# Relation table of a two-layer graph network: all PSUM copies of a tile on ScalarE, VectorE left to the sort, a wait for each bank

**Trace summary.** The page is one execution under the profiler, slowest core; times in us unless marked ns, Lnnn a source line. Parts: engine busy times, 40 slices in busy tenths (PEclk is TensorE's granted clock), DMA queues, the critical chain, the costliest instruction groups (busy, mean ns, idle before and its releaser), DMA issues. The chain is left out here.

```text
span 8089.4 us, 88233 instructions
## 1 busy us (share of the span) xinstructions
PE 5599.6 (69%) x25066; PEld 3817.4 (47%) x25066; DVE 5255.2 (65%) x11856; ACT 1837.1 (23%) x4464; POOL 3461.3 (43%) x3440
## 2 busy tenths in 40 slices
PE   5877774555455555338878788888899999950991
PEld 2445652333334443224634343444777777740661
DVE  5557777888888877664377566666666666661333
ACT  0333332222223322122222100000222222210220
POOL 0000006777777777500000255555666677615005
PEclk8998886777777777679899799999899999965996
DMA  4100004444455555400022222222233333332123
GB/s 144 41 24 1 1 3 119 123 123 125 123 127 132 133 130 130 97 23 0 6 101 110 97 71 70 71 73 74 85 92 90 91 96 96 90 72 78 60 64 106
DMA packets 310170, 665.84 MB, mean 82 GB/s; under 512 B 77964, under 2 KB 173950, under 8 KB 302701
## 3 DMA queue, kind: packets, MB, share of 16 engines
q0 software_dynamic: 180352, 455.22, 22.3%
q1 hardware_dynamic: 129367, 205.30, 7.5%
HBM read 546.51 MB, written 113.55 MB: 82 GB/s over the span
## 5 line engine op out<-in xcount | busy, mean ns | idle before, releaser
L2039 POOL DMA_INDIRECT ag_rows<-table,row_src x1612 | 1584.5, 983 | 2139.6 <-POOLq L2836 1174.2
L1121 POOL DMA_INDIRECT at_rows<-table,row_dst x1612 | 1634.9, 1014 | 491.0 <-issue 448.6
L1287 PE MATMUL at_p_a<-at_rows,at_hot 128*125 128x264 f32 x3224 | 1141.2, 513 | 993.3 <-issue 973.4
L1287 PEld LDWEIGHTS at_p_a<-at_rows,at_hot 128*125 128x125 f32 x3224 | 710.7, 246 | 1181.7 <-issue 1041.2
L1250 DVE TENSOR_TENSOR acc<-acc,at_p_a 125x264 f32 x1612 | 687.0, 426 | 244.1 <-PE at_p_a L1287 101.1
L2399 PE MATMUL mo_p_e<-ag_rows,ag_hot 128*125 128x256 f32 x2192 | 651.6, 423 | 274.3 <-DVE acc L2244 240.7
L2244 DVE TENSOR_TENSOR acc<-acc,mo_p_e 125x256 f32 x1096 | 459.2, 419 | 498.6 <-PE mo_p_e L2399 306.6
L2399 PEld LDWEIGHTS mo_p_e<-ag_rows,ag_hot 128*125 128x125 f32 x2192 | 391.5, 199 | 489.5 <-DVE acc L2244 385.3
L2148 DVE TENSOR_TENSOR mo_prod<-mo_far,mo_twice 125x256 f32<-125x256 f32 x1600 | 580.1, 419 | 51.2 <-issue 44.7
L1073 POOL PARTITION_ALL_REDUCE sb_top<-sb_top x1 | 0.4, 397 | 1217.8 <-DVE sb_top L1044 1217.8
L1237 DVE TENSOR_TENSOR at_rows<-at_rows 128x1024 f32<-128x1024 f32 x496 | 496.6, 1022 | 22.0 <-ACT at_rows L1169 21.7
(11 more groups left out here) (477 smaller groups left out, 9995.2 us busy)
## 6 DMA issues: line engine op xcount, KB each, us to landing
at_wide<-node_t SPq DMA_DIRECT2D x124, 406.2 KB
table<-rt_row SPq DMA_DIRECT2D x50, 1000.0 KB
at_rows<-table,row_dst POOLq DMA_INDIRECT x1612
ag_rows<-table,row_src POOLq DMA_INDIRECT x1612
moe_in<-ones SPq DMA_DIRECT2D x1, 13440.0 KB
ex_space<-moe_in SPq DMA_DIRECT2D x105, 128.0 KB, 2.2
moe_out<-ex_space SPq DMA_DIRECT2D x105, 128.0 KB, 1.7
table<-row SPq DMA_DIRECT2D x50, 128.9 KB
```

What stands on the lines that cost most here:

```text
L1121: pool.indirect_dma_start(out=rows[n % 3][:, g, :], out_offset=None, in_=m.table0, in_offset=bass.IndirectOffsetOnAxis(ap=row_i[:, n * G + ...
L1287: pe.matmul(p_a[k % BANKS][0:P, 0:TW], hot[n % 2][:, g, :], rows[n % 3][:, g, :], start=True, stop=True).then_inc(s_agg, 1)
L2039: pool.indirect_dma_start(out=rows[:, i % RING, j, :], out_offset=None, in_=m.table1, in_offset=bass.IndirectOffsetOnAxis(ap=row_i[:, 2 * ...
```

**Timings so far.**

| what | value |
|---|---|
| time, median of 3 (lowest to highest) | 8108.78 us (8102.15 to 8118.59) |
| profiled execution: its time, its span | 8091.15 us, 8089.4 us |
| mean granted TensorE clock | 0.838 |
| matmuls of the table, first and last start | 4079.3 us, 4559.7 us |
| matmul of 512 columns, min / median / max | 591 / 592 / 1217 ns |
| copy of a bank, median | 585 ns on ScalarE, 682 ns on VectorE |

**Task.**

```python
def _L1_gnn_ref(x, edge_index, edge_type, weight, bias):
    row, col = (edge_index[0], edge_index[1])
    xt = jnp.einsum('ni,rio->rno', x, weight)        # 8 x 6250 x 256
    messages = xt[edge_type, col]
    out = jax.ops.segment_sum(messages, row, num_segments=num_nodes)
    return jax.nn.relu(out + bias)
...
xn = _layernorm(x, axis=-1)
x = x + _L1_gnn_ref(xn, edge_index, edge_type_8, L1_gnn_weight, L1_gnn_bias) + _L1_mix_ref(xn[None], ...)[0]
```

**Change tried.** ScalarE copies all four banks of a tile and the transposed tile too, and it normalises two tiles ahead instead of one. VectorE's stream holds only the sort steps. The two semaphores of the copies become one, which counts banks: TensorE waits for bank k of the last tile just before it writes bank k again, and the table's transfer waits for all four. Weaving on TensorE and ScalarE stays.

```diff
@@ -1745,8 +1745,8 @@
         p_t = [ps(f"rt_p_t{u}", [128, 512]) for u in range(2)]
         p_w = [ps(f"rt_p_w{k}", [128, 512]) for k in range(4)]
         p_k = [ps(f"rt_p_k{k}", [128, 512]) for k in range(2)]
-        s_w, s_xn, s_tr, s_xt, s_mm, s_even, s_odd = (sem("rt_" + x) for x in (
-            "s_w", "s_xn", "s_tr", "s_xt", "s_mm", "s_even", "s_odd"))
+        s_w, s_xn, s_tr, s_xt, s_mm, s_bank = (sem("rt_" + x) for x in (
+            "s_w", "s_xn", "s_tr", "s_xt", "s_mm", "s_bank"))
         s_out = [sem(f"rt_s_out{u}") for u in range(2)]
         s_keys, s_cols, s_turned, s_copied = (sem("rt_" + x) for x in ("s_keys", "s_cols", "s_turned", "s_copied"))
         plan = table_plan()
@@ -1757,20 +1757,11 @@
                     sp.dma_start(w[:, c, :, :], a["L1_gnn_weight"][:, 128 * c:128 * c + 128, :].rearrange("r p o -> p r o")).then_inc(s_w, 16)
                 sp.dma_start(keys[0][:, :], m.src_keys).then_inc(s_keys, 16)
                 for n in range(NT):
-                    sp.wait_ge(s_even, n + 1)
-                    sp.wait_ge(s_odd, n + 1)
+                    sp.wait_ge(s_bank, 4 * n + 4)
                     sp.dma_start(m.table1.rearrange("(n r) c -> n r c", r=R)[n * P:n * P + P, :, :],
                                  row[n % 2][:, :, :]).then_inc(s_out[n % 2], 16)
                 for u in range(2):
                     sp.wait_ge(s_out[u], NT // 2 * 16)
-
-            def copies(eng, copy, n, k0, s_done):
-                if n >= 2:
-                    eng.wait_ge(s_out[n % 2], 16 * (n // 2))
-                for k in (k0, k0 + 2):
-                    eng.wait_ge(s_mm, n * 4 + k + 1)
-                    ins = copy(row[n % 2][:, 2 * k:2 * k + 2, :].rearrange("p r c -> p (r c)"), p_w[k][0:P, :])
-                ins.then_inc(s_done, 1)
 
             @block.scalar
             def _(act):
@@ -1780,12 +1771,27 @@
                     act.activation(xn[n % 2][:, :], m.x[:, n, :], ACT.Identity, scale=m.rstd[:, n:n + 1],
                                    bias=m.nmr[:, n:n + 1]).then_inc(s_xn, 1)
 
+                def copy_xt(n):
+                    act.wait_ge(s_tr, n + 1)
+                    if n >= 2:
+                        act.wait_ge(s_mm, (n - 1) * 4)
+                    act.copy(xt[n % 2][:, :, :].rearrange("p c n -> p (c n)"), p_t[n % 2][:, 0:2 * P]).then_inc(s_xt, 1)
+
                 def row_work():
                     norm(0)
+                    copy_xt(0)
+                    norm(1)
                     for n in range(NT):
                         if n + 1 < NT:
-                            norm(n + 1)
-                        copies(act, act.copy, n, 0, s_even)
+                            copy_xt(n + 1)
+                        if n + 2 < NT:
+                            norm(n + 2)
+                        if n >= 2:
+                            act.wait_ge(s_out[n % 2], 16 * (n // 2))
+                        for k in range(4):
+                            act.wait_ge(s_mm, n * 4 + k + 1)
+                            act.copy(row[n % 2][:, 2 * k:2 * k + 2, :].rearrange("p r c -> p (r c)"), p_w[k][0:P, :]
+                                     ).then_inc(s_bank, 1)
                         yield
 
                 def take(t):
@@ -1812,20 +1818,6 @@
 
             @block.vector
             def _(dve):
-                def copy_xt(n):
-                    dve.wait_ge(s_tr, n + 1)
-                    if n >= 2:
-                        dve.wait_ge(s_mm, (n - 1) * 4)
-                    dve.tensor_copy(xt[n % 2][:, :, :].rearrange("p c n -> p (c n)"), p_t[n % 2][:, 0:2 * P]).then_inc(s_xt, 1)
-
-                def row_work():
-                    copy_xt(0)
-                    for n in range(NT):
-                        if n + 1 < NT:
-                            copy_xt(n + 1)
-                        copies(dve, dve.tensor_copy, n, 1, s_odd)
-                        yield
-
                 def sort_work():
                     dve.memset(row_i[:, CH:CH + G], 0)
                     dve.wait_ge(s_keys, 16)
@@ -1881,7 +1873,7 @@
                     dve.drain()
                     yield
 
-                weave(plan, sort=sort_work(), rows=row_work())
+                weave([x for x in plan if x == "sort"], sort=sort_work())
 
             @block.tensor
             def _(pe):
@@ -1900,10 +1892,9 @@
                         if n + 1 < NT:
                             turn(n + 1)
                         pe.wait_ge(s_xt, n + 1)
-                        if n >= 1:
-                            pe.wait_ge(s_even, n)
-                            pe.wait_ge(s_odd, n)
                         for k in range(4):
+                            if n >= 1:
+                                pe.wait_ge(s_bank, 4 * n + k - 3)
                             for c in range(2):
                                 mm = pe.matmul(p_w[k][0:P, :], xt[n % 2][:, c, :],
                                                w[:, c, 2 * k:2 * k + 2, :].rearrange("p r o -> p (r o)"),
```

**Effect.** The edit saved 1.1% of the run time.

The changed kernel takes 8018.86 us (median of 4, 8006.54 to 8027.74) against 8112.35 us before (median of 4, one execution more than in the table above; 8102.15 to 8118.59): a ratio of 0.9885, with a 95% interval of 0.9867 to 0.9903, so 93.5 us less. The profiled execution took 8027.74 us, its span 8026.0 us.

A forecast was written before the change was run, and what follows sets the result against it. TensorE was taken to set the stage's pace, busy 422 us and idle about 69 us more beside the first weights' wait; 45 + 8 - 7 = 46 us less gave 8063 us, range 8042 to 8090.

The forecast's parts named there:

- the second step below: At the key turns, VectorE freed of copying gives back 8 of 20.7 us; waits moving to ScalarE cost 7 us.
- The wait for all four banks: TensorE, before each tile, idles 30.8 us until VectorE's row copy; with the next term, 45 of 48.7 us come back.
- the normalised tile behind the last copy: TensorE idles 17.9 us for ScalarE's normalised tile; having it a step earlier takes this wait away.
- The reason given for the first: TensorE needs all four banks of the last tile copied, and VectorE reaches its copies only after its sort steps.
- The short sort phases: At key turns in these phases TensorE still waits for VectorE, so only 8 of 20.7 us come back.
- ScalarE's new waits: Waits that move to ScalarE with the copies give 7 us back.
- The transfers: The table's transfer moves 116 GB/s at a DMA share of 0.29, so it has room.
- the forecast way to a slower end: Late table transfer holds ScalarE's single queue; 1 us per tile over 50 tiles gives 8113 us; slower 0.04.
- the sum: The stage's gain, 45 + 8 - 7 = 46 us, should show whole in the kernel's time.

The follow-up runs named there:

- the first two parts alone: The kernel before with a wait for each bank and ScalarE normalising two tiles ahead, VectorE still copying: 8058.99 us, ratio 0.9948.

**Why the prediction was wrong.**

The direction and the place were right: the gain lies in this stage, and TensorE's waits there are what went. The size was not. 46 us less were forecast, 8063 us with a range of 8042 to 8090; 93.5 us less were measured, 8018.86 us, below the range. Of the 43.4 us that the stage gave beyond the forecast (89.4 against 46), 34.7 us come from the second step below and 8.7 us from the first. The main cause of the outcome is that TensorE no longer waits for VectorE and ScalarE: the stage's matmuls went from 480.4 to 391.0 us from first to last, and TensorE from 44.04 to 49.24 us busy in 50.

- **The wait for all four banks, and the normalised tile behind the last copy, were to give 45 us back, out of 48.7 us shown as idle.** Mechanism right, size somewhat low. With a wait for each bank and normalising two tiles ahead put into the kernel before, and the copies left where they were, the stage's matmuls took 53.7 us less. The wait for each bank alone was worth 28.3 us, and taking it out of the changed kernel cost 27.2 us; normalising two tiles ahead alone was worth 25.9 us. The reason given for the first was half right: VectorE was late in 9 of 33 plain cycles (cycles between two tiles with no key turn), but the commonest one lost 0.8 to 0.9 us with VectorE on time, because the last bank must be copied before the next tile may start. And a wait cost more of the cycle than its row showed: one of 0.66 us lengthened the cycle by 0.82 to 0.90 us (from 7.08 to between 7.90 and 7.98), one of 1.17 us by about 1.4 us.
- **VectorE, freed of copies, was to give back only 8 of the 20.7 us at the key turns, and the wait that moves to ScalarE was to cost 7 us: 1 us in sum.** This is the step that failed. Moving the copies, on top of the other two parts, took 35.7 us off the matmuls (426.7 to 391.0): 22.1 at the key turns and 13.6 in the other cycles, where VectorE had been late with the transposed tile. The short sort phases were thought to hold TensorE in any case. But with no tile to stop at, VectorE runs ahead by as much as the sort lets it, and TensorE's wait for its keys fell to 0.4 us, from 16.7 us before and 17.0 us with the first two parts alone. VectorE's own waits for turned keys, a sign of that lead, rose from 30.0 to 96.3 us. Two runs took that lead away again, each in its own way: a bare wait for each tile's last matmul, with no work, made the stage 18.7 us longer; 94.1 us of operations that do nothing for the result, with no such wait, made it 27.6 us longer. Each was put into the changed kernel. How the 35.7 us divide between tie and load in the kernel before stays open, for the two overlap.
- **ScalarE's new waits were to cost 7 us.** They cost next to nothing: 33 plain cycles of 7.08 to 7.09 us leave no room for them. The transfers were forecast to have room, at 116 GB/s and a DMA share of 0.29. They were late at times: at 132 GB/s and 0.32 ScalarE waited 78.1 us for the table's transfers, 38 times, at most 3.6 us, after 3.5 us in one wait before. But TensorE's weight loads waited only 3.1 us for ScalarE's copies. So the forecast way to a slower end, a late transfer holding ScalarE's queue, did occur and stayed off TensorE's path. A likely reason, which no run tests, is the wait for each bank: a bank copied late has most of a cycle of 7 us before it is written again. With one wait for all four banks in the changed kernel the stage was slower, and the transfers were hardly late, 5.0 us in all.
- **The clock was left out of the sum.** In the kernel before, the granted clock fell around a wait of TensorE of 3.89 us for the sorted keys, which began at about 4401 us.

Two windows show it (us, busy time of PE, PEld, DVE, ACT and POOL with their instructions, granted clock, DMA share, GB/s). Before:

```profile
4400.00:4410.00 10.00, 4.94 (x20) 3.21 (x18) 6.27 (x12) 2.84 (x6) 0.00 (x0) 0.66 0.32 129
4410.00:4420.00 10.00, 9.34 (x21) 4.35 (x22) 3.94 (x6) 1.67 (x3) 0.00 (x0) 0.83 0.02 9
```

The changed kernel in the same windows:

```profile
4400.00:4410.00 10.00, 10.00 (x26) 4.48 (x25) 9.70 (x9) 3.74 (x8) 0.00 (x0) 1.00 0.32 134
4410.00:4420.00 10.00, 10.00 (x26) 4.36 (x25) 6.70 (x12) 4.21 (x9) 0.00 (x0) 1.00 0.31 131
```

An estimate of its cost comes from the times from start to start. Past the first tile, 17 steps between matmuls of one tile took 0.56 to 0.85 us instead of 0.43, 6.4 us in all, and after 4400 us 42 steps inside the key turns took 0.21 to 0.27 us instead of 0.11, 4.6 us in all. The changed kernel has no such step. So about 11 of the 89.4 us are the lower clock that the waits brought with them; they lie inside the steps above and are not to be added to them. No run isolates the clock by itself.

Why idle rows of TensorE came out short can be read from one matmul: its record lasts 592 ns, while the next starts 430 ns after it (16 in 6.87 us). The part past 430 ns counts as busy even where TensorE then has nothing to start. The Trainium skill, in "Perfetto Trace Analysis", Summary: the profiler window per engine type, says that TensorE's reported end is estimated, and that semaphore propagation is not in the record; this trace fits the first, by those 592 against 430 ns, and no run here shows the second.

**What to carry to other kernels.**

Read what a wait costs from the start-to-start cycle of the engine that sets the pace, not from its idle row: compare a cycle that waits with one that does not, in the same trace. Where two streams are woven on an engine, an engine that is tied to the slower stream cannot run ahead for the moments when the other stream hands over; taking the tie and the load away can be worth more than any wait named in the rows, as the 35.7 us here. Wait for the buffer that is written next, not for the whole set: it saved about 0.8 us in a plain cycle.

**What the runs showed of the hardware.**

In the kernel before, the granted TensorE clock fell around single waits in an otherwise busy stage. Around the one of 3.89 us before the key turn at 4404.98 us it was 0.66 on average from 4400 to 4410 us, so partly at 1.2 instead of 2.4 GHz, 0.83 in the next 10 us and 1.00 in the 10 us after those; the tile's first matmuls of 512 columns were recorded as 1062 instead of 592 ns and started 0.85 instead of 0.43 us apart. In the changed kernel, without such waits, it stayed at 1.00 there. ScalarE's copy of a bank went on at 586 ns while the table was written at 132 GB/s and a DMA share of 0.32, against 585 ns at 116 GB/s and 0.29 before. At that share transfers were not always on time: in the whole stage ScalarE waited for them 38 times, 78.1 us in all.
